# Attention with the product with V two steps behind the scores, in two half groups of 256 columns

**Profiler page.** The page is one execution under the profiler, slowest core; times in us unless marked ns, Lnnn a source line. Parts: engine busy times, 40 slices in busy tenths (PEclk is TensorE's granted clock), DMA queues, the critical chain, the costliest instruction groups (busy, mean ns, idle before and its releaser), DMA issues.

```text
span 1959.2 us, 37832 instructions
## 1 busy us (share of the span) xinstructions
PE 1807.9 (92%) x10948; PEld 857.5 (44%) x10948; DVE 1547.5 (79%) x1909; ACT 1341.4 (68%) x2618; POOL 115.5 (6%) x156
## 2 busy tenths in 40 slices
PE   6999999998999999999999999999999999999997
PEld 5888888853333333333333333333333333333332
DVE  6566666668888888888888888888888888888881
ACT  4555555526777777777777777777777777777775
POOL 2011111100000000000000000000000000000000
PEclk9999999998999999999999999999999999999998
DMA  4444444522111111111111111111111111111100
GB/s 148 131 131 130 129 130 129 148 65 58 40 50 40 49 42 55 45 51 40 49 39 49 49 38 49 40 55 46 51 40 49 38 49 39 49 38 50 45 24 12
DMA packets 78981, 123.08 MB, mean 63 GB/s; under 512 B 11488, under 2 KB 47712, under 8 KB 78944
## 3 DMA queue, kind: packets, MB, share of 16 engines
q1 hardware_dynamic: 76640, 114.21, 20.0%
q0 software_dynamic: 2304, 8.39, 1.5%
HBM read 70.65 MB, written 50.86 MB: 62 GB/s over the span
## 4 chain that ended last, share of the span: by engine, by line
PE 56%; ACT 14%; DVE 4%; issue 3%; ACTq 0%; POOL 0%
PE ps_out L973 26%; PE ps_scores L961 22%; ACT probs L831 14%; PE ps_maxima L150 8%; DVE max_halves L870 4%; ACT o_t L846 0%; ACTq L94 0%; PE ps_maxima L988 0%; POOL out L816 0%; POOL Y L813 0%; DVE o_norm L901 0%; DVE rec L896 0%; PE ps_maxima L981 0%
## 5 line engine op out<-in xcount | busy, mean ns | idle before, releaser
L870 DVE TENSOR_REDUCE max_halves<-ps_maxima 128x2 f32<-128x1024 f32 x1008 | 1216.8, 1223 | 195.9 <-PE ps_maxima L150 186.0
L831 ACT ACTIVATE probs<-ps_scores 128x512 f32<-128x512 f32 x2048 | 1063.9, 603 | 375.5 <-PE ps_scores L961 375.0
L961 PE MATMUL ps_scores<-q_stack,k_stack 50*128 50x512 f32 x2048 | 687.7, 476 | 108.9 <-ACT probs L831 108.8
L961 PEld LDWEIGHTS ps_scores<-q_stack,k_stack 50*128 50x128 f32 x2048 | 274.0, 185 | 771.2 <-ACT probs L831 739.2
L973 PE MATMUL ps_out<-probs,v_tile 128*17 128x512 f32 x4096 | 542.7, 602 | 1.2 <-ACT probs L831 1.2
L150 PE MATMUL ps_maxima<-k_stack,q_stack 48*128 48x512 f32 x2016 | 518.4, 425 | 12.1 <-DVE max_halves L870 5.7
L150 PEld LDWEIGHTS ps_maxima<-k_stack,q_stack 48*128 48x128 f32 x2016 | 204.8, 187 | 35.2 <-DVE max_halves L870 33.1
L373 ACT ACTIVATE hf<-psA,b1c 128x512 f32<-128x512 f32 x128 | 89.9, 702 | 131.0 <-PE psA L574 130.4
L973 PEld LDWEIGHTS ps_out<-probs,v_tile 128*17 128x17 f32 x4096 | 68.4, 96 | 177.5 <-ACT probs L831 147.8
L813 POOL TENSOR_TENSOR Y<-Y,o_norm 128x256 f32 (+1 forms) x64 | 46.5, 727 | 1444.8 <-DVE o_norm L901 1444.8
L374 ACT ACTIVATE hh<-psA,b1c 128x512 fp32r<-128x512 f32 x128 | 90.1, 704 | 0.0
(11 more groups left out here) (76 smaller groups left out, 919.8 us busy)
## 6 DMA issues: line engine op xcount, KB each, us to landing
qk_parts<-qk_st SPq DMA_DIRECT2D x128, 256.0 KB
q_stack<-qk_parts SPq DMA_DIRECT2D x128, 128.0 KB
k_stack<-qk_parts SPq DMA_DIRECT2D x128, 128.0 KB
v_pairs<-v_st SPq DMA_DIRECT2D x16, 544.0 KB, 6.9
v_tile<-v_pairs SPq DMA_DIRECT2D x64, 136.0 KB
xin<-x SPq DMA_DIRECT2D x16, 512.0 KB, 6.9
q_stack<-qk_parts SPq DMA_DIRECT2D x128, 64.0 KB
k_stack<-qk_parts SPq DMA_DIRECT2D x128, 64.0 KB
```

The source lines that it names most:

```text
L831: nc.scalar.activation(pr[:, t % NP, s, :], sc[:, score_bank(j, 4 * t + s), :], ACT.Exp, scale=1.0 / D ** 0.5).then_inc(probs_ready, 1)
L870: nc.vector.tensor_reduce(mpart[:, j % 2, 2 * i:2 * i + 2], mx[:, max_side(j, i), :, :], AX_X, ALU.max).then_inc(twos_taken, 1)
L961: nc.tensor.matmul(sc[:, score_bank(j, s), :], ks[r][rows, kt * P:(kt + 1) * P], qs[r][rows, qh * BANK:(qh + 1) * BANK], start=True, stop= ...
```

**Timings so far.**

- median of 3 runs: 1964.99 us
- profiled execution, its span: 1961.18 us, 1959.2 us
- TensorE matmul busy, span: 1807.9 us (92%)
- VectorE busy, span: 1547.5 us (79%)
- ScalarE busy, span: 1341.4 us (68%)
- between 700 and 1000 us: TensorE, VectorE, ScalarE busy: 276.37, 257.30, 221.21 us
- granted TensorE clock there: 1.00

**Task.**

```
B, S, D, H, Hd = 8, 1024, 256, 16, 16; d_ff = 1024; all float32
xn  = layernorm(x)
q, k, v = xn @ Wq.T, xn @ Wk.T, xn @ Wv.T, in 16 heads of 16
attn = softmax(q @ k.T / sqrt(256), over the keys)
ffn = relu(xn @ quantize(W1).T + b1) @ quantize(W2).T + b2
out = x + attn @ v + ffn
```

**Modification.** The product of step t is issued in step t + 2 instead of t + 1, and in two halves of 256 of the 512 columns (queries): the first half after the first two scores and their maxima, the second at the end of the step. In the second half of a step the two maxima matmuls stand between the third and the fourth score slot, and the two maxima matmuls of a group change places. The copy of a pair's output moves from step 0 to step 2 of the next pair.

```
+LAG = 2
...
-                        if t == 0 and not (first and j == 0):
+                        if t == LAG and not (first and j == 0):
 
                             copy_o(it, j - 1)
...
-                for a in range(2):
+                for a in (1, 0):
                     mm = max_matmul(nc, mx[:, max_side(j, i), a, :], qs[r], ks[r], 2 * i + a)
...
-            def products(it, j, t):
+            def products(it, j, t, half):
 
                 r = j % UN
-                waitp(pe, probs_ready, it, j, SLOTS, 4 * t + 4)
-                if t == 0:
-                    waitp(pe, o_copied, it, j, 1, 0)
+                if half == 0:
+                    waitp(pe, probs_ready, it, j, SLOTS, 4 * t + 4)
+                    if t == 0:
+                        waitp(pe, o_copied, it, j, 1, 0)
+                cols = slice(half * BANK // 2, (half + 1) * BANK // 2)
                 for g in (3, 2, 1, 0):
                     qh, a = g // 2, g % 2
-                    mm = nc.tensor.matmul(po[32 * g:32 * g + VC, :], vt[:, r, t, a * VC:(a + 1) * VC],
-                                          pr[:, t % NP, 2 * qh + a, :], start=(t == 0),
-                                          stop=(t == STEPS - 1))
-                mm.then_inc(pv_mm, 1)
+
+                    mm = nc.tensor.matmul(po[32 * g:32 * g + VC, cols], vt[:, r, t, a * VC:(a + 1) * VC],
+                                          pr[:, t % NP, 2 * qh + a, cols], start=(t == 0 and half == 0),
+                                          stop=(t == STEPS - 1), skip_group_check=True)
+                if half:
+                    mm.then_inc(pv_mm, 1)
...
                             score_slot(it, j, 4 * t + 2 * n)
-                            score_slot(it, j, 4 * t + 2 * n + 1)
+                            if n == 0:
+                                score_slot(it, j, 4 * t + 1)
                             if maxing:
                                 max_two(it, j + ahead, 2 * g + n)
-                            if n == 0:
-                                if t:
-                                    products(it, j, t - 1)
-                                elif not (first and j == 0):
-                                    products(it, j - 1, STEPS - 1)
+                            if n == 1:
+                                score_slot(it, j, 4 * t + 3)
+                            if t >= LAG:
+                                products(it, j, t - LAG, n)
+                            elif not (first and j == 0):
+                                products(it, j - 1, STEPS + t - LAG, n)
...
-            products(NIT - 1, UN - 1, STEPS - 1)
+            for t in range(STEPS - LAG, STEPS):
+                for half in range(2):
+                    products(NIT - 1, UN - 1, t, half)
```

**Effect.** Slower: a run takes 9.8% more time than it did.

The changed kernel takes 2163.29 us (median of 4 runs, 2145.0 to 2180.22) beside 1964.32 us before: ratio 1.0982, 95% interval 1.0896 to 1.1068. It is 10% slower; 1842 us was forecast.

The account below looks back on a forecast made before the run. Attention was taken as bound by a 2.83 us loop between engines, afterwards by VectorE: 20.6 us a pair, plus 0.4 copy wait and 0.6 jitter and transposes, 21.6 for 23.4; 120 us less over 64 pairs, 1842 us, range 1800 to 1895.

Parts of the forecast that it names:

- The new length of the step: Attention loop of waits between engines: one half product of 0.56 us left in it, 2.82 to 2.40 us, under VectorE's 2.45.
- The wait for the copy: TensorE before each pair's first product: stands some 1.4 us behind two exponentials and the output copy; 0.4 us left unhidden.
- the time of sixteen starts a step: Products issued as halves: 0.07 us for a second start, included in the 0.56 us of a half.
- The rival: Short matmuls bound by sixteen starts and weight loads: half 0.8 us, step near 2.7, pair 23.9, 1990 us; slower 0.08.

**Why the prediction was wrong.**

The changed kernel is slower (2163.29 us for 1964.32) because TensorE stops in two new places and its clock then falls to half. With the copy of the output moved ahead of two exponentials it took 1931.54 us, with TensorE's loop written out 2055.5 us, and with both 1789.52 us, on the same half groups and the same lag. The loss and the hidden gain are thus in these two stops and their tails: counted from the profiled 2155.07 us, 224 and 100 us singly, 366 together.

**The new length of the step: right in its number, not in what sets it.** The forecast was that a half product takes 0.56 us, that the loop from one score through an exponential to the next falls from 2.82 to 2.40 us a step, and that VectorE's 2.45 then sets the pace. Where the clock was full, a half took 0.56 us and a step 2.44 us, and the exponential was out of the chain. But the chain then held TensorE's matmuls alone: two half products, four scores and four maxima matmuls, 0.56 + 0.43 + 0.24 + 0.56 + 0.42 + 0.24 = 2.45 us. The prediction never added these up. With both stops gone TensorE's maxima matmuls waited 2.7 us for VectorE's reductions, and these 32.2 us for the matmuls (waiting instruction, what ended it: us in total, times, longest):

```profile
PE ps_maxima L151 <- DVE max_halves L871: 2.7, 5, 0.9
DVE max_halves L871 <- PE ps_maxima L151: 32.2, 88, 0.9
```

So TensorE's own work sets the pace, and that it is as long as VectorE's is luck for the forecast. VectorE was then busy 290 of 300 us, and a pair took 1100 / (851 / 16) = 20.7 us, where 21.6 had been forecast.

**The wait for the copy: seen, but wrongly sized, and this is the first failed step.** The prediction had the 1.4 us for which TensorE would stand behind the two exponentials and the copy, and let the second maxima buffer hide all but 0.4 of it. The wait came as foreseen, 95.5 us in 63 waits, 1.5 each, but the buffer hid none of it. VectorE ran dry for 1.55 us or more behind 62 of the 63 (behind the last, it had no reduction left). Two of them, behind the stops that ended at 1005.92 and at 1058.19 us, and the stretch of the second with its clock (the third number from the end):

```profile
1007.85 1.23 DVE L871 TENSOR_REDUCE max_halves<-ps_maxima 128x2 f32<-128x1024 f32 x1 [2.16 <-PE ps_maxima L151]
...
1059.53 3.68 DVE L871 TENSOR_REDUCE max_halves<-ps_maxima 128x2 f32<-128x1024 f32 x3 [1.57 <-PE ps_maxima L151]
```

```profile
1056.00:1060.00 4.00, 2.49 (x30) 0.84 (x26) 2.43 (x3) 2.65 (x6) 0.00 (x0) 1.00 0.31 74
```

Behind the first stop the matmuls ran at half clock, and the maxima came later still. Behind the second the clock was 1.00 throughout, and the stop of 1.51 us still cost VectorE 1.57. The likely reason is the step above: TensorE has as much to do in it as VectorE, and so gets no lead that the buffer could hold.

**The clock: left out, and the largest term of the copy's harm.** The prediction took 1.00 for granted, as it stood in the profile before. There the stops were many and short (445 waits for exponentials, none over 0.7 us) and the clock of the attention part was 0.99; in the changed kernel it was at 0.50 behind 46 of the 63 stops for the copy, and there a step took 4.27 us in place of 2.44. With the early copy no wait for it was over 0.6 us, and the clock fell behind none of them. The Trainium skill, "TensorE: Matmul & The Clock Gate", section "HAM oscillation — how this bites in real kernels", says that idle gaps of TensorE send its clock to half, and that the work behind each gap starts slow; the 0.50 behind the stops here agrees. The page's gaps are waits for DMA, longer than these; that a stop of 1.50 us can be enough is what this trace adds. The sum is an estimate from the profiled executions: with the early copy TensorE's wait for it fell by 95.5 - 12.8 = 83 us. The attention part had 2 x (1 - 0.83) x 1713 = 582 us at half clock, with the early copy 2 x (1 - 0.92) x 1489 = 238; each such microsecond gives back 1 - 2.44 / 4.27 = 0.43, so 344 of them 148 us. Together 231 us, where the spans differ by 2153.1 - 1929.0 = 224. By this estimate about two thirds of the copy's harm was the clock, and one third the wait. The 42 us that both edits gave beyond the sum of the two fit the same account: 486 us at half clock were left with the loop written out and 27 with both, so that of 582 the two edits took 440 singly and 555 together, and 115 x 0.43 = 49 us.

**The length of TensorE's program: left out, the second failed step.** The prediction counted the time of sixteen starts a step, and not that they must be fetched. The four products became eight, in 32 steps of each loop pass; fetches rose from 21 packets to 157, and TensorE stood 6.5 us at each of 13 turns of the loop, 85.0 us in all. Written out alone, the loop gave back 100 us. That the length does it, and not the lag, is shown by the kernel before with its products cut in two in their old place: 144 fetches, 13 stops, 2041.48 us, with its step unchanged at 2.83 us. That it is the branch back, and not the fetching as such, is shown by the loop written out: 107 fetches and no such stop. The Trainium skill, "Runtime: NRT & Kernel Launch", section "Instruction fetch mechanics", gives TensorE 128 KiB for instructions, filled in blocks of 16 KiB, and says that a taken branch to a target outside the current window of two pages waits for the fetch. The trace agrees on the block, 2.57 MB / 157 = 16 KB a packet, and on the wait at the branch. It does not agree on two pages: written out, a pass of the changed kernel is up to 107 / 16 = 6.7 packets, and the kernel before, with three quarters of its matmuls (10,948 of 15,044), turned its loop without a stop and with 21 fetches in the whole span. So its pass was kept, though by this estimate it is longer than two. That the longer pass no longer fits is the likely reading; what was fetched for each turn, (2.57 - 0.34) / 13 = 0.17 MB, is more than the page's 128 KiB, but the length of the pass in the loop was not measured.

**The rival: the wrong mechanism.** The prediction named a slower outcome at 1990 us, if the starts and weight loads made a half cost 0.8 us. A half cost 0.56 us, and two of them in a row 0.99 where the whole took 0.98. The time did come out slower, but not by that road.

**What stays open.** Why the stop at the loop's turn was 2.7 us with the halves in their old place and 6.5 with the change, at 144 and 157 fetches, is not known. Behind 17 of the 63 stops for the copy, 1.5 to 1.7 us long, the clock stayed at 1.00; what decides that was not tried. And the halves were not tried apart from each other without the lag, nor behind each other with it.

**What to carry to other kernels.**

When a change lets an engine run closer to its limit, list every wait that it puts on TensorE and keep each one short, since a stop can cost its own length and then a stretch at half clock: here one copy placed behind two exponentials, and not ahead of them, cost 224 us over 63 pairs. Add up that engine's own work in a step too: one that has no time to spare cannot make a stop good. When a change multiplies the instructions in a loop, compare the instruction queue's packets before and after; if they grow with the passes, write that engine's loop out or make its body shorter. Test the parts singly before giving up a slow change: here it was worth 9% once its two stops were taken away.

**What the runs showed of the hardware that was not expected.**

- Two matmul groups of 256 columns directly behind each other took 0.99 us, one of 512 columns 0.98 us.
- TensorE's program in a straight line, 1.75 MB in 107 fetches, ran without a stop at the former turns; the same work in a loop whose pass was fetched again each time stopped 6.5 us at each turn.
- Behind 46 of 63 stops of about 1.5 us TensorE's clock was at 0.50, for 4 to 14 us after each of the 42 at which it fell, while TensorE worked on; behind 17 it stayed at 1.00. Waits of up to 0.7 us, 445 of them, left it at 0.99 on average in the kernel before.
